# A gated cross-attention layer on Trainium2: second batch's x loaded with features on partitions, its statistics sent as rows through DRAM

### Which function is being tuned?

```python
def xattn(query, ctx, Wq, Wk, Wv, Wo):
    q, k, v = (split_into_heads(a @ W) for a, W in ((query, Wq), (ctx, Wk), (ctx, Wv)))
    scores = einsum('bhqd,bhkd->bhqk', q, k) / sqrt(64)
    scores = where(abs(i - j) > 128, -inf, scores)
    return merge_heads(softmax(scores) @ v) @ Wo

def ffn(x, W_r, W_k, W_v, mu_r, mu_k):
    x_prev = shift x by one token
    xr, xk = mu_r * x + (1 - mu_r) * x_prev, mu_k * x + (1 - mu_k) * x_prev
    return sigmoid(xr @ W_r) * (square(relu(xk @ W_k)) @ W_v)

x = x + tanh(g_xattn) * xattn(layernorm(x), ctx, ...)     # layernorm: (x - mean) / sqrt(var + 1e-5)
x = x + tanh(g_ffn) * ffn(layernorm(x), ...)
```

### What does the change do?

For the second batch, the host also hands over x transposed (`x_t`), which is loaded straight into the place of xT. The tokens that go to partition p for the statistics are now 4p to 4p+3, so that a mean or an inverse root of all 512 tokens is stored to DRAM as one contiguous row from a 128x4 tile; both rows are then loaded broadcast to all partitions. VectorE subtracts the mean row from x_t in one operation and multiplies by the root row in four; ScalarE makes the high parts, GpSimd the low parts. The transposes of the second batch are gone, PLAN has new units (`rowstats`, `rows`, `centre`, `scaled`), and job k(2) now stands before q(2).

```diff
--- before.py
+++ after.py
@@ -102,12 +102,11 @@
     out += [job("k", 0), ("stats", 0, 0), job("v", 0, 0, 0), ("stats", 0, 1), ("apply", 0, 0), split("q", 0),
             job("v", 0, 0, 1), ("apply", 0, 1), ("stats", 0, 2), ("stats", 0, 3), split("k", 1),
             job("x", 0, 0), job("v", 0, 0, 2), ("apply", 0, 2), ("apply", 0, 3), split("ctx", 1, 0), job("x", 0, 1),
-            job("v", 0, 0, 3), job("x", 0, 2), job("x", 0, 3), split("ctx", 1, 1), job("k", 1),
-            split("ctx", 1, 2), job("q", 0), split("ctx", 1, 3), ("stats", 1, 0), split("q", 1), ("stats", 1, 1),
-            job("v", 1, 0, 0), ("apply", 1, 0), ("stats", 1, 2), job("v", 1, 0, 1), ("apply", 1, 1), ("stats", 1, 3),
-            job("q", 1), ("apply", 1, 2)]
-    out += [("scores", 0, 0), job("x", 1, 0), ("apply", 1, 3), job("x", 1, 1), job("v", 1, 0, 2), ("scores", 0, 1),
-            job("x", 1, 2), job("x", 1, 3), job("v", 1, 0, 3), ("scores", 0, 2)]
+            job("v", 0, 0, 3), job("x", 0, 2), job("x", 0, 3), split("ctx", 1, 1), ("rowstats",), job("k", 1),
+            split("ctx", 1, 2), job("q", 0), ("rows", 0), split("ctx", 1, 3), split("q", 1),
+            ("rows", 1), job("v", 1, 0, 0), job("v", 1, 0, 1), ("centre",), job("q", 1)]
+    out += [("scores", 0, 0), ("scaled", 0), ("scaled", 1), job("v", 1, 0, 2), ("scores", 0, 1),
+            ("scaled", 2), ("scaled", 3), job("v", 1, 0, 3), ("scores", 0, 2)]
     return out
 
 
@@ -122,8 +121,9 @@
         ka, kb = (job("k", s + 1, half=h) for h in range(2))
         qa, qb = ([job("q", s + 2, half=h)] if s + 2 <= LAST else [] for h in range(2))
         if s == 1:
+            ka, kb = (job("q", 2, half=h) for h in range(2))
             qa, qb = (job("q", 3, half=h) for h in range(2))
-            return ([job("q", 2), ("scores", 0, TILES - 1), turn[0], ka, score[0], turn[1], kb, score[1]] + early
+            return ([job("k", 2), ("scores", 0, TILES - 1), turn[0], ka, score[0], turn[1], kb, score[1]] + early
                     + [turn[2], qa, score[2], qb, value[0], score[3], value[1]] + late)
 
         v = [job("v", s % BATCHES, 1, t) for t in range(TILES)] if s in (PAIRS, PAIRS + 1) else []
...
@@ -294,7 +297,7 @@
         first_stage = at("first_stage", 144 * KB, [P, FIRST_STAGE, 512])
         second_x = at("second_x", 144 * KB, [P, TILES, D])
         first_xn = at("first_xn", 164 * KB, [P, TILES, D])
-        second_xn = [at(f"second_xn{i}", o, [P, D]) for i, o in enumerate((174 * KB, OUT_SB, OUT_SB + N * 4))]
+        xt_raw, rows = at("xt_raw", 56 * KB, [P, DT, N]), at("rows", OUT_SB, [P, 2, N])
 
         wo_p = [at("wo_first_parts", 80 * KB, [P, 2, PAIRS // 2, D], F32R),
                 at("wo_second_parts", 0, [P, 2, PAIRS // 2, D], F32R)]
...
@@ -430,8 +432,9 @@
             def load_x(b):
                 if b == 1:
                     sp.wait_ge(split_by_vector, TILES)
+                tokens = x[b].rearrange("t p d -> (t p) d").rearrange("(p t) d -> t p d", t=TILES)
                 for t in range(TILES):
-                    sp.dma_start(x_tile(b, t), x[b, t]).then_inc(x_loaded[b][t], 16)
+                    sp.dma_start(x_tile(b, t), x[b, t] if b == 0 else tokens[t]).then_inc(x_loaded[b][t], 16)
 
             def load_x_again():
                 sp.wait_ge(scored, TILES * (LAST + 1))
@@ -453,6 +456,8 @@
             def double_k(s):
 
                 sp.wait_ge(job_hi, job_value(("k", s)))
+                if s == 2:
+                    sp.wait_ge(scored, TILES)
                 for h in range(2):
                     for to in range(2):
                         sp.dma_start(k_twice[to * HEAD:(to + 1) * HEAD, s % 2, h, :].bitcast(F32),
@@ -484,6 +489,8 @@
                 load_chunk(c)
             load_x(1)
             double_k(0)
+            for d in range(DT):
+                sp.dma_start(xt_raw[:, d, :], x_t[1, d]).then_inc(xt_loaded, 16)
             for n in "kr":
                 sp.dma_start(mu[n][:, :], mu_of[n]).then_inc(small_loaded, 16)
             for i, g in enumerate((g_attn, g_mix)):
@@ -500,12 +507,12 @@
             for c in loads.get(1, []):
                 load_chunk(c)
             for s in range(1, LAST + 2):
-                if s == 1:
-                    stack_q(2)
                 if s == LAST - 2:
                     load_heads(0, 0)
                 if s < LAST:
                     double_k(s + 1)
+                if s == 1:
+                    stack_q(2)
                 if s == LAST - 1:
                     for c in loads.get(s, []):
                         load_chunk(c)
...
@@ -573,7 +580,10 @@
                     if not first:
                         pe.wait_ge(*split_done(weights_for(name, s)))
                     if name == "q":
-                        pe.wait_ge(job_done, job_value(("x", b, TILES - 1)))
+                        if b == 0:
+                            pe.wait_ge(job_done, job_value(("x", b, TILES - 1)))
+                        else:
+                            pe.wait_ge(x_done, DT)
                 order = [(d, a, c) for d in range(DT) for a, c in PRODUCTS]
                 count = len(order)
                 for n in {None: range(count), 0: range(count // 2), 1: range(count // 2, count)}[half]:
@@ -807,6 +817,20 @@
                     act.wait_ge(q_stacked if what[0] == "q" else k_doubled, 64 * what[1])
                 act.activation(dst[HI], bank, ACT.Copy).then_inc(job_hi, 1)
 
+            def store_rows():
+                act.wait_ge(rows_ready, 1)
+                for a in range(2):
+                    act.dma_start(ln_rows[a], x_mean_rstd[:, a, :]).then_inc(rows_stored, 16)
+
+            def load_rows():
+                act.wait_ge(rows_stored, 32)
+                act.dma_start(rows[:, :, :].rearrange("q a n -> q (a n)"),
+                              ln_rows.rearrange("(b a) p t -> b (a p t)", b=1).to_broadcast([P, 2 * N])).then_inc(rows_loaded, 16)
+
+            def x_hi_part(d):
+                act.wait_ge(x_scaled, d + 1)
+                act.activation(xT[1][:, HI, d, :], xt_raw[:, d, :], ACT.Copy).then_inc(x_hi, 1)
+
             def exps(s, i):
 
                 for h in range(2):
@@ -821,7 +845,7 @@
 
                     act.wait_ge(split_by_vector, VECTOR_IN_START)
                     act.wait_ge(split_by_pool, len([c for c in CHUNKS[:FIRST_STAGE] if c in BY_POOL]))
-                    act.wait_ge(x_normed, BATCHES * TILES)
+                    act.wait_ge(rows_ready, 1)
                 for h in range(2):
                     act.wait_ge(tr_full, 6 * s + 2 * g + h + 1)
                     act.activation(pT[:, h, HI, first:first + n, :], tr_ps[h][:, 0:n * P].rearrange("p (n m) -> p n m", m=P),
...
@@ -954,11 +982,30 @@
                 dve.tensor_scalar(var_eps[:, t:t + 1], mean_var[:, t, 1:2], EPS, None, ALU.add).then_inc(ln_step, 1)
 
             def ln_apply(b, t):
-                if (b, t) == (1, 3):
-                    dve.wait_ge(job_full, job_value(("x", 1, 0)))
                 dve.wait_ge(rstd_ready, TILES * b + t + 1)
-                dve.tensor_scalar(xn_tile(b, t), x_tile(b, t), mean_var[:, t, 0:1], rstd[:, t:t + 1],
+                dve.tensor_scalar(first_xn[:, t, :], x_tile(b, t), mean_var[:, t, 0:1], rstd[:, t:t + 1],
                                   ALU.subtract, ALU.mult).then_inc(x_normed, 1)
+
+            def row_statistics():
+                for t in range(TILES):
+                    dve.wait_ge(x_loaded[1][t], 16)
+                    if t == 0:
+                        dve.wait_ge(ln_step, 3 * TILES)
+                    dve.bn_stats(stats[:, t, :], x_tile(1, t)).then_inc(row_step, 1)
+                wait_alone(dve, row_step, TILES, dve_passed)
+                for t in range(TILES):
+                    dve.bn_aggr(x_mean_rstd[:, :, t], stats[:, t, :]).then_inc(row_step, 1)
+                dve.wait_ge(row_step, 2 * TILES)
+                dve.tensor_scalar(x_var_eps[:, :], x_mean_rstd[:, 1, :], EPS, None, ALU.add).then_inc(row_step, 1)
+
+            def centre():
+                dve.wait_ge(xt_loaded, 16 * DT)
+                dve.wait_ge(rows_loaded, 16)
+                dve.tensor_tensor(xt_raw[:, :, :], xt_raw[:, :, :], rows[:, 0:1, :].to_broadcast([P, DT, N]), ALU.subtract).then_inc(x_centred, 1)
+
+            def scale_x(d):
+                dve.wait_ge(x_centred, 1)
+                dve.tensor_tensor(xt_raw[:, d, :], xt_raw[:, d, :], rows[:, 1, :], ALU.mult).then_inc(x_scaled, 1)
 
             def mask(s, i):
 
@@ -984,6 +1031,8 @@
                                       pT[:, h, HI, first:first + n, :].bitcast(F32), ALU.subtract).then_inc(tr_done, 1)
 
             def add_halves(s, h):
+                if (s, h) == (0, 0):
+                    dve.wait_ge(x_scaled, DT)
                 if h == 0 and s in SPILLED and SPILLED.index(s) >= 2:
                     dve.wait_ge(stored[SPILLED.index(s) % 2], 16 * (SPILLED.index(s) // 2))
                 dve.wait_ge(pv_half, 2 * s + h + 1)
...
@@ -1177,6 +1232,15 @@
```

(45 more changed lines are left out.)

### What does the profiler show before the change?

One profiled execution on the slowest core, in us unless ns is written; L12 is line 12 of the kernel. 1 busy time (PEld: TensorE's weight loads), 2 busy tenths in 40 slices (PEclk: granted clock), 3 DMA queues, 4 the chain that ended last, 5 costly groups with the idle time before them and its releaser, 6 DMA issues.

```text
span 381.3 us, 6234 instructions; the slowest of 8 cores (376.8 to 381.3 us)
## 1 busy us (share of the span) xinstructions
PE 370.5 (97%) x1974; PEld 316.6 (83%) x1974; DVE 278.6 (73%) x688; ACT 235.1 (62%) x563; POOL 155.0 (41%) x217
## 2 busy tenths in 40 slices
PE   6899999999999999999999999999999999999996
PEld 4577888998899897888889988888888888888885
DVE  4587868876987787547377779797877987589514
ACT  4444458887888867645568888987656343733410
POOL 1341324364446543422206543955555556160000
PEclk9899999999999999999999999999999999999999
DMA  7954544446545664343314556495167111002003
GB/s 176 329 134 112 132 87 109 98 113 168 164 108 148 174 157 123 83 110 84 83 31 110 164 140 161 96 247 162 28 176 231 37 29 28 2 0 83 29 0 111
DMA packets 29424, 43.40 MB, mean 114 GB/s; under 512 B 4176, under 2 KB 10576, under 8 KB 29392
## 3 DMA queue, kind: packets, MB, share of 16 engines
q1 hardware_dynamic: 29392, 43.01, 42.2%
HBM read 20.98 MB, written 5.24 MB: 69 GB/s over the span
## 4 chain that ended last, share of the span: by engine, by line
PE 77%; DVE 9%; DMA 5%; ACT 4%; issue 2%; SPq 1%; POOL 1%; DVEq 0%; POOLq 0%; ACTq 0%
PE job L585 16%; PE job L674 10%; PE score L682 9%; PE job L599 8%; PE out L682 8%; PE tr L631 7%; PE out L654 7%; PE score L617 4%; PE score L620 4%; DMA first_stage<-wv 2%; PE out L599 2%; DVE probs L970 2%; DVE pT L983 2%; DMA ring<-wq 2%; ACT probs L815 2%
## 5 line engine op out<-in xcount | busy, mean ns | idle before, releaser
L1184 POOL TENSOR_SCALAR probs<-probs,inv_sums 128x256 f32<-128x256 f32 (+1 forms) x128 | 67.8, 543 | 122.8 <-DVE inv_sums L977 122.8
L815 ACT ACTIVATE probs<-probs,neg_max 128x256 f32<-128x256 f32 (+1 forms) x128 | 70.7, 557 | 14.9 <-DVE neg_max L970 14.7
L970 DVE CUSTOM_DVE_ANT_0 probs<-score,band 128x256 f32<-128x256 f32 (+1 forms) x128 | 57.0, 482 | 2.8 <-PE score L620 2.0
L983 DVE TENSOR_TENSOR pT<-tr,pT 128x512 fp32r<-128x512 f32 (+1 forms) x96 | 53.1, 594 | 6.9 <-ACT pT L827 5.6
L585 PE MATMUL job<-ctxT,wqk 128*128 128x512 f32 x192 | 54.2, 419 | 1.8 <-ACT ctxT L801 1.3
L827 ACT ACTIVATE pT<-tr 128x512 fp32r<-128x512 f32 (+1 forms) x96 | 45.3, 520 | 14.7 <-PE tr L631 14.5
L585 PE MATMUL job<-xT,wqk 128*128 128x512 f32 x180 | 47.2, 399 | 0.0
L631 PE MATMUL tr<-ident,probs 128*128 128x128 f32 x320 | 43.6, 273 | 0.3 <-POOL probs L1184 0.3
L585 PEld LDWEIGHTS job<-ctxT,wqk 128*128 128x128 f32 x192 | 35.0, 196 | 9.4 <-ACT ctxT L801 1.9
L654 PE MATMUL out<-pT,v 128*128 128x256 f32 (+3 forms) x256 | 42.3, 308 | 0.0
L631 PEld LDWEIGHTS tr<-ident,probs 128*128 128x128 f32 x320 | 36.7, 140 | 3.7 <-DVE pT L983 1.0
(11 more groups left out here) (136 smaller groups left out, 624.0 us busy)
## 6 DMA issues: line engine op xcount, KB each, us to landing
k_twice<-k_hi SPq DMA_DIRECT2D x64, 128.0 KB, 3.2
q_stack<-q_parts SPq DMA_DIRECT2D x64, 128.0 KB, 2.3
heads<-out_sb SPq DMA_DIRECT2D x12, 256.0 KB, 4.1
heads_raw<-heads SPq DMA_DIRECT2D x8, 384.0 KB, 5.0
ring<-wk SPq DMA_DIRECT2D x9, 256.0 KB, 4.5
ring<-wq SPq DMA_DIRECT2D x9, 256.0 KB, 3.2
x<-x SPq DMA_DIRECT2D x8, 256.0 KB, 8.6
ring<-wo SPq DMA_DIRECT2D x8, 256.0 KB, 3.5
```

The costliest lines, as they stand in the source:

```text
L815: act.activation(probs[:, h, score_span(i)], probs[:, h, score_span(i)], ACT.Exp, bias=neg_max[:, c:c + 1], scale=-1.0, accum_out=sums[:, ...
L970: nc.vector.tensor_tensor_reduce(out=probs[:, h, score_span(i)], in0=score_ps[h][:, 0:n], in1=band[:, at_key:at_key + n], scale=-(HEAD ** ...
L983: dve.tensor_tensor(pT[:, h, LO, first:first + n, :], tr_ps[h][:, 0:n * P].rearrange("p (n m) -> p n m", m=P), pT[:, h, HI, first:first + ...
L1184: pool.tensor_scalar(probs[:, h, score_span(i)], probs[:, h, score_span(i)], inv_sums[:, c:c + 1], 1.0, ALU.mult, ALU.mult).then_inc(norme ...
```

### How long did it take before?

| | us |
|---|---|
| median of 3 runs (lowest to highest) | 381.77 (381.44 to 382.73) |
| span of the profiled execution, slowest core (all cores) | 381.3 (376.8 to 381.3) |
| TensorE matmuls busy in it | 370.5 (97%) |
| VectorE busy | 278.6 (73%) |
| ScalarE busy | 235.1 (62%) |
| GpSimd busy | 155.0 (41%) |

### What did the forecast say?

TensorE was taken to bound the kernel: -1.75 us of transposes, +0.8 at the first value job and +0.3 at a turn sum to -0.65 us, hence 381.1 us, range 379.6 to 383.2.

### Faster or slower?

The kernel now needs 2.4% more time.

The changed kernel takes 390.99 us (390.50 to 391.25, 4 runs) against 381.61 us (381.42 to 382.73, 4 runs) before: 1.0237 times as long, 95% interval 1.0218 to 1.0257. It is slower by 9.4 us. The forecast was 381.1 us, range 379.6 to 383.2.

A forecast was written before the change was run, and what follows sets the result against it.

The forecast's parts named there:

- TensorE sets the pace: From 40 to 50 us TensorE is busy for all 10.00 us, so removed work gains its length and new waits cost theirs.
- transposes are worth their length: Removing the second batch's sixteen transposes, 0.87, 0.44 and 0.44 us in the chain of waits, gains 1.75 us together.
- delays the second batch's first value job by 0.8 us: Four statistics ahead of k(1) on VectorE and two ScalarE stores make the ctx part that job awaits late: 0.8 us charged.
- the rows are back near 43 us: Mean and root rows return through DRAM near 43 us; small copies of this stage land in 2.3 us, others up to 7.
- the subtraction ends near 45 us: VectorE's subtraction of the mean row from x_t, 2048 columns, was to end near 45 us, after the rows return.
- the first mask moves by 1 to 2 us: VectorE's first mask, at 45.10 us before, was to move 1 to 2 us.
- the value job behind the scores hides it: TensorE's value job was to cover the first mask's move of 1 to 2 us, so nothing was charged for it.
- busy time on VectorE: VectorE's load hardly changes: statistics, apply and low parts, about 8.8 us, become statistics, subtraction and multiplies, about 8 us.
- GpSimd's low parts cost 0.3 us in front of a turn of probabilities: Four low parts of about 1.3 us between GpSimd's first normalisations may delay the turn at 55.77 us: 0.3 us charged.
- rows that land late: Rows landing in 7 us instead of 3 hold up masks and low parts; TensorE waits some 3 us: 383.2 us.
- the sum of -0.65: Net forecast: -1.75 us for transposes, +0.8 at the first value job, +0.3 at the turn, giving -0.65 us.
- the two small waits: The charges of 0.8 us at the second batch's first value job and 0.3 us at the turn; if hidden, 380.0 us.

### Why was the prediction wrong?

The kernel became 9.4 us slower (390.99 against 381.61 us), where 0.65 us faster was forecast.

The main cause is that VectorE comes late to the masks for which TensorE's scores wait, because the second batch's new path puts a wait for a DRAM round trip, one large subtraction and a row of handovers in front of them. Before, the four tiles of x went one by one through statistics, apply and transposes, between other small operations. After the change nothing of x can be used until all statistics are made, stored to DRAM (5.08 us in the chain of waits), loaded back broadcast (4.66 us) and subtracted (2.29 us in one VectorE operation); VectorE works in order, so the masks of the first scores stand behind it. On the slowest core TensorE waited 5.5 us for masks, where it had not waited at all before.

With the load no longer waiting for the statistics and the store, and all work kept, the kernel took 387.47 us: that is 3.5 us. Leaving out also the broadcast load, the subtraction and the multiplies brought it from 387.72 to 383.80 us, another 3.9 us (3.3 by the ratios 1.0148 and 1.0061); what each of the three is worth by itself was not tried. (Both of these kernels had q(2), the first q job that reads the second batch's x, ahead of k(2); that order made no difference in either of two comparisons: 391.10 against 390.99, 387.72 against 387.47 us.) The last 2 us are shown for the order with q(2) first only: there q(2) waits 2.00 us for low parts of x that GpSimd makes late, and a ctx part is late by 0.40 us, less the 1.75 us of transposes that are gone; 0.3 us lies outside the span, and 1.1 us stays open.

Step by step:

- That TensorE sets the pace and that transposes are worth their length: this stands, but the gain was a small one to begin with, 1.75 us, and no run showed it as a gain. Even with x neither subtracted nor scaled the kernel was 1.0061 times as long as before.
- That putting the four statistics together and issuing stores delays the second batch's first value job by 0.8 us: right in mechanism, near in size. TensorE waited 1.17 us there on the slowest core, 0.4 us on the others, where the chain before shows 0.08 us.
- That the rows are back near 43 us and the subtraction ends near 45 us: wrong in size. They were back at 44.9 us, and the subtraction ended at 47.3. The price of the copies was taken from copies of 128 KB that land in 2.3 us; the store that the load waited for, 16 bytes from each of 128 partitions, took 3.2 to 5.1 us on the eight cores, and the 512 KB load 4.7 to 6.8 us. The Trainium skill, page "DMA: Bandwidth & Descriptors", section "Anatomy of one DMA — SWDGE (gpsimd) path", puts most of a transfer's fixed cost of about 2 us down to the receipt of the last write, heaviest where the target is HBM. That is said of transfers issued by GpSimd; this store to DRAM was issued by ScalarE and took longer than that figure on every core, and no run shows what its time went into.
- That the first mask moves by 1 to 2 us and the value job behind the scores hides it: this is the step that failed. It put the cost of late masks at nothing. The mask was moved from 45.10 to 47.82 us, more than the one value job covers, and the scores behind it waited 1.11, 1.21 and 1.49 us on the slowest core, each for a further mask; on six other cores the first wait alone was 2.38 to 3.45 us. A late mask is not one delay: the next mask stands behind a multiply, ScalarE's high part behind it, the exponentials, another high part and the value copy, and handovers of this kind were added twice. With the rows early and the first mask back in its old place the next two waits were still 0.42 and 1.48 us. I counted busy time on VectorE (8.8 us against 8, borne out: 277.8 us in all against 278.6) and not the length of the line.
- That GpSimd's low parts cost 0.3 us in front of a turn of probabilities: wrong in its reason. In the changed kernel TensorE never waited for a low part: the last was made by 58.03 us, GpSimd was then idle for 1.00 us until a late mask let it normalise, and q(2) came at 60.64. They cost much where q(2) comes first: 2.00 us with the subtraction and multiplies left out, 3.57 us with all work kept.
- That moving k(2) ahead of q(2) costs nothing: not even named as a term. It moves the wait. q(2) and q(3) then follow each other through one buffer, ScalarE waits 4.0 us for the copy, and the scores of step 2 wait 1.68 us. With q(2) put first again that wait is gone and another of 3.57 us stands at q(2).
- The clock was no term either. After gaps the granted clock fell to half, 1.2 instead of 2.4 GHz: six matmuls took 2.81 us instead of 1.63 behind the 1.68 us gap, and with q(2) first twelve took 5.46 us. From the first scores of step 2 to the next the slowest core lost 2.1 us, about 1.8 of it to the clock. The Trainium skill ("TensorE: Matmul & The Clock Gate", section "Part 1: The HAM clock gate") tells of these two clocks and of idling as what lowers it; the falls behind gaps in these rows agree. Core 6, on which the clock did not fall, had the shortest span after the change, 384.0 us, still longer than any core before (at most 381.3), so the clock is a part of the loss and not the whole.
- The strongest way to be slower, rows that land late, was named with the right mechanism, but priced at one wait of 3 us. (Its 383.2 us is also off by its own terms: 3 us on top of the sum of -0.65 is 384.1, and 3 us in place of the two small waits is 383.0.) The waits in the slowest core's timeline add up to 1.17 + 1.11 + 1.21 + 1.49 + 1.68 = 6.7 us, with about 1.8 us of clock on top.

Counted from the start of job k(1), the slowest core after is behind by 8.7 us at the value matmuls of 88 us: 6.7 of waits and 1.8 of clock less 1.75 of transposes are 6.7 us of it. The other 2.0 us are smaller delays; about 0.9 of them stand in front of three turns of probabilities, each some 0.3 us late. At the end it is behind by 7.6 us; of the 1.1 us caught up, 0.5 lie between 100 and 150 us, where TensorE was busy 49.48 us before and 50.00 after. Beside the span, the distance between time and span grew by about 0.7 us, and the cause was not isolated. It is not ScalarE's queue, since the kernel before with two loads issued by ScalarE took 381.92 us against 382.11; and it is not the input x_t alone, since without the broadcast load, the subtraction and the multiplies it grew by 0.3 us only. How much of the 1.1 us that stay open in that kernel is due to the extra megabyte of x_t was not tried.

### What carries over to other kernels?

When a saturated engine loses 1.75 us of work at the price of a new path for its input, price the path first: follow the data from its first statistic to its first use, with the landing times of transfers of that very shape, and compare its end with the time at which the engine now asks for it. Equal busy time says nothing where work moves from tile by tile to all at once and every engine keeps its order; by these timelines an operation that waits for a transfer belongs behind the small ones on which the critical engine depends, though no run here tried that placing. A gap on TensorE can cost about twice its length, since the clock may fall behind it: here 1.68 us of gap and about 1.8 us of clock on the slowest core.

### What did the runs show of the hardware?

- Two stores of 2 KB, 16 bytes from each partition, took 3.0 and 5.1 us to land on the slowest core; copies of 128 KB in the same stage took 2.6 us (median). Over the eight cores the first of the two took 1.6 to 4.4 us and the second, which the load waits for, 3.2 to 5.1 us.
- The lowered clock follows some gaps and not others, and the length of the gap does not settle which. After 3.57 us twelve matmuls ran at half speed (5.46 us). After the same gap of 2.00 us in front of q(2), with x neither subtracted nor multiplied, the granted clock over 50 to 56 us was 0.72 on two cores and 1.00 on six. After the same gap of 1.48 us, with the rows not waited for, it was 0.72 over 56 to 62 us on four cores and 1.00 on the other four.
- Which engine issues a transfer matters by its place in that engine's order. With the row store and load issued by SyncE behind its q copies the kernel took 393.9 us, 3 us more than with ScalarE, although ScalarE no longer waited 3.1 us for the store. The Trainium skill ("DMA: Bandwidth & Descriptors", "Issuing engines are not separate DMA queues") says that issuing from several engines saves only the issue time. In this trace the issues took 0.3 to 1.2 us each, and the loss went with the later place in the order: the rows were there at 48.8 us instead of 44.9.
